# The opening of a mixture-of-experts attention stage in another order, on 8 cores of Trainium2

## The chip, the cores and the metric

The kernel runs on all 8 cores of one Trainium2 chip, each core with its own share of the tokens and no message between cores. The metric is the device time in microseconds of the slowest core, from start to end of one execution.

## What is computed

A perceiver block: cross attention of `x` (64 batches, 32 tokens, 256 features) to a context, linear attention over all tokens, and then the block in which the change lies, a mixture-of-experts attention followed by a two-layer feed-forward. Cut to that block:

```python
def _gate(x, Wsel):                       # 16 heads, 8 experts, the best 2
    s = jax.nn.sigmoid(jnp.einsum('bsd,hed->bhse', x, Wsel))
    _, idx = jax.lax.top_k(s, K)
    return s * jax.nn.one_hot(idx, E, dtype=s.dtype).sum(-2)

def _moe_attn(x, Wq, Wk, Wv, Wo, Wsel_v, Wsel_o):
    q = _rope(jnp.einsum('bsd,hdp->bhsp', x, Wq))
    k = _rope(jnp.einsum('bsd,hdp->bhsp', x, Wk))
    v = jnp.einsum('bsd,bhse,hedp->bhsp', x, _gate(x, Wsel_v), Wv)
    att = jax.nn.softmax(jnp.einsum('bhsp,bhtp->bhst', q, k) / np.sqrt(P), axis=-1)
    o = jnp.einsum('bhst,bhtp->bhsp', att, v)
    return jnp.einsum('bhsp,bhse,hepd->bsd', o, _gate(x, Wsel_o), Wo)
...
src = _layernorm(x)
src = _ln(src + _moe_attn(src, ...), ln1_g, ln1_b)
src = _ln(src + relu(src @ W1 + b1) @ W2 + b2, ln2_g, ln2_b)
return x + src
```

## The kernel before

Each core computes 256 tokens of the output: two tiles (`OWN` = 2) of 128 tokens. Engines are called PE (TensorE), DVE (VectorE), ACT (ScalarE), POOL (GpSimd) and SP (SyncE, which here only issues DMAs). Every engine has its own hand-written program, and they meet only at semaphores; the order in which an engine's calls are written is the order in which it works. So an instruction that waits holds back everything written after it on its engine.

`perceive` (until about 491 us) does the two attention stages ahead. Its PE program ends with `turn_own_o` and `project_own_out` (L1234) for each own tile, DVE then adds the result to `x` and takes its mean and variance. An all-engine barrier follows in `build`, and then `mixture_attention` begins.

`mixture_attention` works through 4 quarters of 4 heads, and in each quarter through the two tiles: 8 steps u = 0 to 7 of 4 heads h each. Weights are wanted in a high and a low part, since products of float32 accuracy are made of three fast ones: ACT rounds the raw weights (`round_wo` L1430, `round_wqk`, `round_wv`), and POOL or DVE subtracts to get the low part (`split_wo` L1439, `split_wqk`, `split_wv`). The first quarter's query, key and value weights are split already in `perceive`; those of the output, `wo`, are loaded when the stage opens. POOL makes the 4 splits of `wo` of the first quarter itself. Afterwards a load of the next quarter's weights waits on SP until the split has freed the raw buffer.

The opening, which is what stands ahead of step 0, goes so. `inverse_deviation_vector` (L48) finds 1/sqrt(var) on DVE, with one root on ACT. DVE's `normalize` (L1660) writes each tile twice, to `xn` (one buffer for both tiles) and to `src`. PE's `turn_xn` (L1834) transposes a tile into half a PSUM bank, `turned_x`, the same half for both tiles. ACT's `copy_x` (L1584) copies it to `xnT` and rounds it to `x_hi`; DVE's `split_x` (L1719) makes `x_lo`. Only then may the second tile be turned. On ACT `round_wo(0, 0)`, which waits for a DMA of this stage, stands ahead of both `copy_x`. PE's `project_gates` (L1857) makes, for each tile, the logits of all 4 quarters (256 columns), ACT's `gate_exps` (L1589) takes the exponentials, and the second tile waits for the first tile's exponentials, since both use one part of a bank. DVE then chooses the two best experts of the first quarter in a chain of small operations (`sigmoids`, `find_best`, `lowest_of_best`, `take_out_first`, `keep_gates`, L1681 to L1717), in which the two parts of `rope_products` (L1724) are inserted. PE's `project_qk` (L1842) makes the queries and keys of a step in two parts (s, L1852) of 12 matmuls in the same bank, so the second waits for the first part's `rope_products`. POOL's `rotate` (L1532) adds the products, and `score` (L1865) needs both parts. `project_v` (L1881) makes one head's values of all experts in 6 matmuls; heads alternate between the two banks `vbank`.

In a step DVE runs the softmax (`softmax_front` L1735, `softmax_back`) and the gating of values (`gate_v` L1751), PE turns the attention matrix (`turn_att` L1877), sums values (`sum_v`), turns and projects the gated output (`turn_o`, `project_out`), and POOL gates the output (`gate_o` L1540). In the first two steps DVE also finds the gates of the other three quarters (`later_gates`).

`keep_warm` (L33) transposes an identity matrix into a bank that is not read, so that PE isn't idle; `WARM_TURNS_...` (L1350) are the counts of such turns, those in `step` being `WARM_TURNS_ATT`, before and behind the first `turn_att`.

```python
def keep_warm(nc, g, bank, turns):
    for _ in range(turns):
        nc.tensor.transpose(bank[:, 0:P], g.ident[:, :], g.ident[:, :])
```

## Time and profile before

| what | us |
|---|---|
| median of 3 runs | 690.04 (686.54 to 743.44) |
| the profiled execution | 687.73 |
| its span, first to last instruction of the slowest core (core 4) | 686.0 |
| spans of the 8 cores | 679.6 to 686.0 |
| PE busy in the span | 629.5 (92%) |
| DVE busy in the span | 465.7 (68%) |
| ACT, POOL busy in the span | 402.9 (59%), 360.4 (53%) |

The span is that of core 4, and 1.73 us of the execution's time lie around it. Of the 40 slices of the span, 17.15 us each, PE is busy for 0.9 or more in nearly all until 463 us, and for 0.6 to 0.8 in the five from there to 549 us (0.8 and 0.6 in the last ones of the kernel). The granted clock is 0.9 or more in all slices but two, 0.7 and 0.6 between 480 and 514 us. The change lies there.

### The profile page before, as it was taken

To read this page: it belongs to the slowest core of one execution; us is meant where nothing else is said; L and a number is where in the kernel's file an instruction comes from. 1 tells how busy PE (TensorE), PEld (TensorE's weight loads), DVE (VectorE), ACT (ScalarE), POOL (GpSimd) and SP (SyncE) were. 2 spreads that over 40 slices of the span, in tenths; PEclk is the share of its full clock that TensorE was granted. 3 is DMA by queue.
4 is the path that set the end of the run, shared out by engine and by line. 5 is a ranking of instruction groups with operands and counts; after the bars stand their busy time and mean duration, and the time that the engine had idled before them with its cause. 6 is when DMAs were issued, how large, how long until landed. Compare 5 with 4: busy or idle time off the path is not lost. (4 is left out here: it accounts for less than half of the span.)

```text
span 686.0 us, 23741 instructions; the slowest of 8 cores (679.6 to 686.0 us)
## 1 busy us (share of the span) xinstructions
PE 629.5 (92%) x9718; PEld 563.4 (82%) x9718; DVE 465.7 (68%) x1013; ACT 402.9 (59%) x901; POOL 360.4 (53%) x564
## 2 busy tenths in 40 slices
PE   3989999999999999999999999997678899999886
PEld 3879899898988998989989988886566788888676
DVE  2555675665675756666667665569549998888766
ACT  2657767767667676677776766644431353535341
POOL 5564564564573644645646655144027568786340
PEclk9999999999999999999999999999769999999999
DMA  7352222322223222222221211000184134331000
GB/s 177 68 105 67 66 74 69 97 75 66 75 51 96 76 64 51 58 52 59 50 68 43 59 43 43 13 7 1 31 303 132 62 105 173 118 130 63 1 1 16
DMA packets 42539, 49.85 MB, mean 73 GB/s; under 512 B 24184, under 2 KB 27964, under 8 KB 42432
## 3 DMA queue, kind: packets, MB, share of 16 engines
q1 hardware_dynamic: 42432, 48.33, 25.4%
q8 instruction: 79, 1.29, 0.8%
q14 instruction: 28, 0.23, 0.1%
HBM read 45.94 MB, written 0.33 MB: 67 GB/s over the span
## 5 line engine op out<-in xcount | busy, mean ns | idle before, releaser
L402 POOL TENSOR_TENSOR xa_ctx_lo<-xa_ctx_ring,xa_ctx_hi 128x516 fp32r<-128x516 f32 x64 | 82.4, 1288 | 97.7 <-ACT xa_ctx_hi L539 97.7
L565 ACT ACTIVATE xa_probs<-xa_score,xa_neg_max 128x257 f32<-128x257 f32 x256 | 102.7, 483 | 31.8 <-DVE xa_neg_max L736 31.8
L731 DVE SCALAR_TENSOR_TENSOR xa_kT_lo<-xa_kbank,xa_bk,xa_kT_hi 128x258 fp32r<-128x258 f32 x128 | 61.7, 483 | 51.5 <-ACT xa_kT_hi L552 47.8
L740 DVE COPY xa_probsT<-xa_ptrans 128x512 f32<-128x512 f32 x63 | 43.5, 691 | 72.3 <-PE xa_ptrans L1080 71.9
L552 ACT ACTIVATE xa_kT_hi<-xa_kbank,xa_bk 128x258 fp32r<-128x258 f32 x128 | 61.3, 482 | 42.3 <-PE xa_kbank L1046 41.5
L1046 PE MATMUL xa_kbank<-xa_ctx_hi,xa_wk_hi 128*128 128x258 f32 x256 | 79.7, 311 | 6.7 <-issue 3.4
L736 DVE TENSOR_REDUCE xa_neg_max<-xa_score 128x2 f32<-128x514 f32 x128 | 82.0, 681 | 0.2 <-PE xa_score L1072 0.2
L1080 PE MATMUL xa_ptrans<-ident,xa_probs 128*128 128x128 f32 x508 | 76.3, 273 | 1.3 <-DVE xa_lk_lo L768 0.7
L1059 PE MATMUL xa_vbank<-xa_wv_hi,xa_ctx_hi 128*128 128x256 f32 x256 | 77.2, 302 | 0.0
L1046 PE MATMUL xa_kbank<-xa_ctx_hi,xa_wk_lo 128*128 128x258 f32 x256 | 73.5, 287 | 0.0
L1046 PE MATMUL xa_kbank<-xa_ctx_lo,xa_wk_hi 128*128 128x258 f32 x256 | 73.3, 286 | 0.0
L1059 PE MATMUL xa_vbank<-xa_wv_hi,xa_ctx_lo 128*128 128x256 f32 x256 | 71.8, 281 | 0.0
L1059 PE MATMUL xa_vbank<-xa_wv_lo,xa_ctx_hi 128*128 128x256 f32 x256 | 71.7, 280 | 0.0
L558 ACT ACTIVATE xa_v<-xa_vbank 128x512 f32<-128x512 f32 x64 | 38.2, 597 | 43.4 <-PE xa_vbank L1059 43.4
L1080 PEld LDWEIGHTS xa_ptrans<-ident,xa_probs 128*128 128x128 f32 x508 | 58.8, 141 | 1.7 <-issue 0.8
L1543 POOL TENSOR_TENSOR mo_gated_o<-mo_o,mo_gate 128x512 f32<-128x512 f32 x32 | 36.6, 1146 | 42.8 <-ACT mo_o L1604 42.5
L1046 PEld LDWEIGHTS xa_kbank<-xa_ctx_hi,xa_wk_hi 128*128 128x128 f32 x256 | 49.3, 192 | 10.7 <-issue 8.7
L1093 PEld LDWEIGHTS xa_vbank<-xa_v,xa_probsT 128*32 128x32 f32 x4096 | 41.8, 110 | 12.8 <-issue 8.7
L1093 PE MATMUL xa_vbank<-xa_v,xa_probsT 128*32 128x17 f32 x4096 | 48.1, 186 | 3.3 <-issue 3.0
L427 POOL TENSOR_TENSOR xa_last_part<-xa_v_last_rows,xa_probs 128x68 f32<-128x68 f32 x64 | 20.1, 314 | 57.8 <-issue 47.0
L1046 PEld LDWEIGHTS xa_kbank<-xa_ctx_lo,xa_wk_hi 128*128 128x128 f32 x256 | 49.8, 194 | 0.0
L1046 PEld LDWEIGHTS xa_kbank<-xa_ctx_hi,xa_wk_lo 128*128 128x128 f32 x256 | 49.5, 193 | 0.0
(364 smaller groups left out, 1822.3 us busy)
## 6 DMA issues: line engine op xcount, KB each, us to landing
xa_ctx_ring<-in_ctxT SPq DMA_DIRECT2D x64, 258.0 KB, 3.0
mo_wv_raw<-in_mo_wv SPq DMA_DIRECT2D x16, 512.0 KB, 4.2
mo_wo_raw<-in_mo_wo SPq DMA_DIRECT2D x16, 512.0 KB, 4.3
xa_o_rows<-xa_o_part SPq DMA_DIRECT2D x248, 8.0 KB, 1.7
xa_v_last_rows<-v_last_dram SPq DMA_DIRECT2D x64, 34.0 KB
mo_wqk_raw<-in_mo_wqk SPq DMA_DIRECT2D x4, 512.0 KB, 4.6
mo_wv_raw<-in_ff_w SPq DMA_DIRECT2D x4, 512.0 KB, 3.9
x<-in_x SPq DMA_DIRECT2D x14, 128.0 KB, 2.6
```

The costliest lines, as they stand in the source:

```text
L402: nc.gpsimd.tensor_tensor(ctx_lo[:, n % CTX_PARTS], ctx_ring[:, n % BPT], ctx_hi[:, n % CTX_PARTS].bitcast(F32), ALU.subtract).then_inc(ct ...
L552: nc.scalar.activation(kT_hi[:, n % 2, c], kbank[c][:, 0:KEY_COLS], ACT.Identity, bias=bk[:, c:c + 1]).then_inc(k_rounded[c], 1)
L558: nc.scalar.activation(v[:, n % 2, :, :, 0:HEAD_DIM], vbank[:, :].rearrange("p (c h d) -> p c h d", c=CH, h=HEADS), ACT.Copy).then_inc(v_c ...
L565: nc.scalar.activation(probs[:, n % 2, gr], score[:, gr, 0:KEYS], ACT.Exp, bias=neg_max[:, gr:gr + 1]).then_inc(probs_ready, 1)
L731: nc.vector.scalar_tensor_tensor(kT_lo[:, n % 2, c], kbank[c][:, 0:KEY_COLS], bk[:, c:c + 1], kT_hi[:, n % 2, c].bitcast(F32), ALU.add, AL ...
L736: nc.vector.tensor_reduce(neg_max[:, 2 * c:2 * c + 2], score[:, 2 * c:2 * c + 2, 0:KEYS], AX_X, ALU.max, negate=True).then_inc(max_ready, 1)
L740: nc.vector.tensor_copy(probsT[:, 1], ptrans[:, :]).then_inc(pT_copied[1], 1)
L1046: ins = nc.tensor.matmul(kbank[c][:, 0:KEY_COLS], w[:, d, feats], part[:, n % CTX_PARTS, d], start=(k == 0), stop=(k == 5))
L1059: ins = nc.tensor.matmul(vbank[:, c * DIM:(c + 1) * DIM], part[:, n % CTX_PARTS, d, keys], w[:, d], start=(k == 0), stop=(k == 5))
L1080: ins = nc.tensor.transpose(area[:, (2 * kc + gr) * P:(2 * kc + gr + 1) * P], probs[:, n % 2, 2 * c + gr, kc * P:(kc + 1) * P], g.ident[:, :])
L1093: ins = nc.tensor.matmul(heads_out[rows, gr], probsT[:, gr // 2, 2 * kc + gr % 2, rows], v[:, n % 2, kc, GROUP_HEADS * gr + j], start=(kc ...
L1543: nc.gpsimd.tensor_tensor(gated_o[:, h % 2].rearrange("p (e d) -> p e d", e=EXPERTS), o[:, h].unsqueeze(1).to_broadcast([P, EXPERTS, MOE_D ...
```

## The change

It makes these edits, all in the opening except where said:

1. `normalize` writes only `src`; the buffer `xn` is gone, and PE turns the tiles from `src`. Each tile has a PSUM area of its own (`turned_x` is a list: half of `sbank`, half of `vbank[1]`), so neither turn waits for the other.
2. `project_gates` is split. `project_first_gates` makes the first quarter's logits of both tiles (64 columns each) ahead of the queries. `project_later_gates(t)` makes those of the other three quarters (192 columns each) between the first part of the queries and the first head's values, into the two banks `outbank`. ACT's exponentials are split in the same way.
3. On ACT both `copy_x` and the first exponentials stand ahead of `round_wo(0, 0)`.
4. On PE `project_v(0)` stands between the two parts of `project_qk`, and the turns that kept PE busy behind each part become 6 ahead of the scores.
5. POOL makes two of the four splits of `wo` behind `rotate`, and the third and fourth within step 0; the two memsets (into which the biases of the feed-forward are loaded later) move there too, and on SP the bias loads move behind the weight loads of all quarters.
6. The counts of turns: 12 new ones at the end of `perceive`; 9 become 20 at the start; (9, 3) become (4, 6) behind the turns of the tiles; (16, 12) become (10, 6) around the first `turn_att`.

```diff
+            keep_warm(nc, g, ptrans, WARM_TURNS_DRAIN)
...
-WARM_TURNS_START, WARM_TURNS_X, WARM_TURNS_QK, WARM_TURNS_ATT, WARM_TURNS_END = 9, (9, 3), 6, (16, 12), 8
+WARM_TURNS_START, WARM_TURNS_X, WARM_TURNS_QK, WARM_TURNS_ATT, WARM_TURNS_END, WARM_TURNS_DRAIN = 20, (4, 6), 6, (10, 6), 8, 12
...
-        turned_x = sbank[:, DIM:]
-        gate_logits = obank[:, DIM:DIM + QUARTERS * GATE_COLS]
         vbank = [bank(f"mo_vbank{i}") for i in range(2)]
+        turned_x = [sbank[:, DIM:], vbank[1][:, 0:DIM]]
...
+        first_logits = obank[:, DIM:DIM + OWN * GATE_COLS]
+        later_logits = [z[:, 0:(QUARTERS - 1) * GATE_COLS] for z in outbank]
...
+                    if first and h > 0:
+                        if h < 3:
+                            split_wo(pool, nc.gpsimd, 0, h + 1)
+                        else:
+                            for raw in (g.ff_b1_raw, g.ff_b2_raw):
+                                ins = nc.gpsimd.memset(raw, 0.0)
+                            ins.then_inc(g.ff_zeroed, 1)
...
-            split_wo(pool, nc.gpsimd, 0, 0)
             for part in range(2):
                 rotate(0, part)
-            for h in range(1, QHEADS):
+            for h in range(2):
                 split_wo(pool, nc.gpsimd, 0, h)
...
+            for t in range(OWN):
+                copy_x(t)
+            first_gate_exps()
             round_wo(act, 0, 0)
             for t in range(OWN):
-                copy_x(t)
-            for t in range(OWN):
-                gate_exps(t)
+                later_gate_exps(t)
...
             def normalize(t):
-                if t > 0:
-                    dve.wait_ge(xn_transposed, t)
-                ins = None
-                for to in (xn[:, :], g.src[:, t]):
-                    made = nc.vector.tensor_scalar(to, g.x[:, t], g.mean_var[:, t, 0:1], g.rstd[:, t:t + 1], ALU.subtract, ALU.mult)
-                    if ins is None:
-                        ins = made.then_inc(xn_ready, 1)
+                nc.vector.tensor_scalar(g.src[:, t], g.x[:, t], g.mean_var[:, t, 0:1], g.rstd[:, t:t + 1], ALU.subtract, ALU.mult).then_inc(xn_ready, 1)
...
             def turn_xn(w):
                 pe.wait_ge(xn_ready, w + 1)
-                if w > 0:
-                    pe.wait_ge(x_split, w)
...
-            for t in range(OWN):
-                project_gates(t)
-            for part in range(2):
-                project_qk(0, 0, part)
-                keep_warm(nc, g, gbank, WARM_TURNS_QK)
-            for h in range(2):
-                project_v(h, h, 0)
+            project_first_gates()
+            project_qk(0, 0, 0)
+            for t in range(OWN):
+                project_later_gates(t)
+            project_v(0, 0, 0)
+            project_qk(0, 0, 1)
+            project_v(1, 1, 0)
+            keep_warm(nc, g, gbank, WARM_TURNS_QK)
             score(0, 0)
```

How the order on PE changes where the two stages meet, before (`ident` is the identity, L36 the turns of `keep_warm`, `mo_wsel` the gate weights):

```order
L1237 MATMUL xa_score<-la_wo,xa_xnT 128x256 x2
L103 UNCONDITIONAL_BRANCH
L1832 UNCONDITIONAL_BRANCH
L36 MATMUL mo_gbank<-ident 128x128 x9
L1839 MATMUL mo_sbank<-ident,mo_xn 128x128 x2
L36 MATMUL mo_gbank<-ident 128x128 x9
L1839 MATMUL mo_sbank<-ident,mo_xn 128x128 x2
L36 MATMUL mo_gbank<-ident 128x128 x3
L1862 MATMUL mo_obank<-mo_wsel,mo_xnT 128x256 x4
L1852 MATMUL mo_qkbank<-mo_x_hi,mo_wqk_hi 128x256
```

and the same place now:

```order
L1237 MATMUL xa_score<-la_wo,xa_xnT 128x256 x2
L36 MATMUL xa_ptrans<-ident 128x128 x12
L103 UNCONDITIONAL_BRANCH
L1836 UNCONDITIONAL_BRANCH
L36 MATMUL mo_gbank<-ident 128x128 x20
L1841 MATMUL mo_sbank<-ident,src 128x128 x2
L36 MATMUL mo_gbank<-ident 128x128 x4
L1841 MATMUL mo_vbank<-ident,src 128x128 x2
L36 MATMUL mo_gbank<-ident 128x128 x6
L1863 MATMUL mo_obank<-mo_wsel,mo_xnT 128x64 x4
L1854 MATMUL mo_qkbank<-mo_x_hi,mo_wqk_hi 128x256
```

Twelve turns stand ahead of the branch that leads to the barrier, and the gate matmuls ahead of the queries have 64 columns in place of 256. The rest of the gates comes behind the queries' first part, with the first head's values; this is the order now, from the last matmul of that part to the first of the second part:

```order
L1854 MATMUL mo_qkbank<-mo_x_hi,mo_wqk_lo 128x256
L1868 MATMUL mo_outbank<-mo_wsel,mo_xnT 128x192 x4
L1894 MATMUL mo_vbank<-mo_wv_hi,mo_x_hi 128x512
L1894 MATMUL mo_vbank<-mo_wv_lo,mo_x_hi 128x512
L1894 MATMUL mo_vbank<-mo_wv_hi,mo_x_lo 128x512
L1894 MATMUL mo_vbank<-mo_wv_hi,mo_x_hi 128x512
L1894 MATMUL mo_vbank<-mo_wv_lo,mo_x_hi 128x512
L1894 MATMUL mo_vbank<-mo_wv_hi,mo_x_lo 128x512
L1854 MATMUL mo_qkbank<-mo_x_hi,mo_wqk_hi 128x256
```

Before, six turns stood in that gap, and both heads' values came behind the second part.

POOL from the opening into step 1, before (`mo_wo_lo`, `mo_wqk_lo` and `mo_wv_lo` are splits, `mo_qk` is `rotate`, `mo_gated_o` is `gate_o`):

```order
L1570 MEMSET ff_b_raw 128x512
L1570 MEMSET x 64x512
L1441 TENSOR_TENSOR mo_wo_lo<-mo_wo_raw,mo_wo_hi 128x1024
L1537 TENSOR_TENSOR mo_qk<-mo_same,mo_cross 128x2x128 x4
L1441 TENSOR_TENSOR mo_wo_lo<-mo_wo_raw,mo_wo_hi 128x1024 x3
L1543 TENSOR_TENSOR mo_gated_o<-mo_o,mo_gate 128x512 x2
L1452 TENSOR_TENSOR mo_wqk_lo<-mo_wqk_raw,mo_wqk_hi 128x1024
L1543 TENSOR_TENSOR mo_gated_o<-mo_o,mo_gate 128x512 x2
L1436 TENSOR_TENSOR mo_wv_lo<-mo_wv_raw,mo_wv_hi 128x1024
```

and now:

```order
L1539 TENSOR_TENSOR mo_qk<-mo_same,mo_cross 128x2x128 x4
L1442 TENSOR_TENSOR mo_wo_lo<-mo_wo_raw,mo_wo_hi 128x1024 x2
L1545 TENSOR_TENSOR mo_gated_o<-mo_o,mo_gate 128x512
L1442 TENSOR_TENSOR mo_wo_lo<-mo_wo_raw,mo_wo_hi 128x1024
L1545 TENSOR_TENSOR mo_gated_o<-mo_o,mo_gate 128x512
L1442 TENSOR_TENSOR mo_wo_lo<-mo_wo_raw,mo_wo_hi 128x1024
L1453 TENSOR_TENSOR mo_wqk_lo<-mo_wqk_raw,mo_wqk_hi 128x1024
L1545 TENSOR_TENSOR mo_gated_o<-mo_o,mo_gate 128x512
L1567 MEMSET ff_b_raw 128x512
L1567 MEMSET x 64x512
L1545 TENSOR_TENSOR mo_gated_o<-mo_o,mo_gate 128x512
L1437 TENSOR_TENSOR mo_wv_lo<-mo_wv_raw,mo_wv_hi 128x1024
```

Two splits of `wo` and the memsets now stand between the outputs that POOL gates in step 0.

## Rows read from the trace of the kernel before

**Rows 1.** Spans and granted clock of two of the eight cores.
```profile
core 2: 684.9 us, clock 0.973
...
core 4: 686.0 us, clock 0.975
```

**Rows 2.** Core 4 in stretches: busy us (instructions) of PE, PEld, DVE, ACT, POOL, clock, DMA, GB/s.
```profile
540.00:560.00 20.00, 18.48 (x196) 15.29 (x196) 19.23 (x33) 8.38 (x15) 9.43 (x10) 0.91 0.14 35
560.00:580.00 20.00, 20.00 (x226) 16.78 (x224) 17.99 (x25) 7.70 (x15) 17.79 (x10) 1.00 0.57 205
```

**Rows 3.** Core 4, timeline of all engines, 489 to 505 us.
```profile
489.38 1.13 PE L1237 MATMUL xa_score<-la_wo,xa_xnT 128*128 128x256 f32 x4 [0.47 <-ACT xa_xnT L609]
...
493.33 0.96 DVE L53 TENSOR_SCALAR var_eps<-mean_var 128x2 f32<-128x2 f32 x1 [1.61 <-PEq L2267]
...
495.56 0.41 DVE L1665 TENSOR_SCALAR mo_xn<-x,mean_var,rstd 128x256 f32<-128x256 f32 x1
...
498.57 1.06 ACT L1432 ACTIVATE mo_wo_hi<-mo_wo_raw 128x1024 fp32r<-128x1024 f32 x1 [2.52 <-DMA mo_wo_raw<-in_mo_wo]
...
500.77 0.66 PE L1839 MATMUL mo_sbank<-ident,mo_xn 128*128 128x128 f32 x2 [2.13 <-DVE mo_x_lo L1721]
...
504.34 2.05 PE L1862 MATMUL mo_obank<-mo_wsel,mo_xnT 128*128 128x256 f32 x4 [0.56 <-ACT mo_gate_exp L1591]
```

**Rows 4.** Core 4, two stretches of 4 us.
```profile
496.00:500.00 4.00, 2.61 (x11) 2.21 (x11) 1.03 (x3) 1.48 (x4) 0.30 (x1) 0.50 1.00 342
...
516.00:520.00 4.00, 2.09 (x38) 1.81 (x25) 3.52 (x6) 0.31 (x1) 4.00 (x2) 1.00 0.28 74
```

**Rows 5.** Core 4, timeline of DVE from the first gates to the second scores.
```profile
506.84 0.23 DVE L1686 TENSOR_SCALAR mo_gate_den<-mo_gate_exp 128x128 f32<-128x128 f32 x1 [4.26 <-ACT mo_gate_exp L1591]
...
508.98 0.69 DVE L1731 TENSOR_TENSOR mo_same<-mo_qkbank,mo_rope_same 128x512 f32<-128x512 f32 x1 [0.27 <-PE mo_qkbank L1852]
...
512.54 0.68 DVE L1731 TENSOR_TENSOR mo_same<-mo_qkbank,mo_rope_same 128x512 f32<-128x512 f32 x1
...
515.58 2.33 DVE L1717 TENSOR_TENSOR mo_gate<-mo_equal,mo_sigmoid 128x128 f32<-128x128 f32 x1
517.83 0.28 DVE L1738 TENSOR_REDUCE mo_row_max<-mo_sbank 128x4 f32<-128x128 f32 x1
...
531.35 0.28 DVE L1738 TENSOR_REDUCE mo_row_max<-mo_sbank 128x4 f32<-128x128 f32 x1
```

**Rows 6.** Core 4, timeline of PE, 510 to 521 us.
```profile
510.41 0.36 PE L1852 MATMUL mo_qkbank<-mo_x_hi,mo_wqk_hi 128*128 128x256 f32 x1 [0.82 <-DVE mo_cross L1731]
...
512.45 0.48 PE L1888 MATMUL mo_vbank<-mo_wv_hi,mo_x_hi 128*128 128x512 f32 x1
...
515.44 0.75 PE L1873 MATMUL mo_sbank<-mo_qk 32*32 32x32 f32 x64
516.13 1.97 PE L36 MATMUL mo_gbank<-ident 128*128 128x128 f32 x16
520.31 0.33 PE L1879 MATMUL mo_sbank<-ident,mo_att 128*128 128x128 f32 x1 [2.21 <-DVE mo_att L1749]
```

**Rows 7.** Core 4, timeline of POOL, 515 to 529 us.
```profile
515.36 7.13 POOL L1441 TENSOR_TENSOR mo_wo_lo<-mo_wo_raw,mo_wo_hi 128x1024 fp32r<-128x1024 f32 x3
522.56 1.04 POOL L1543 TENSOR_TENSOR mo_gated_o<-mo_o,mo_gate 128x512 f32<-128x512 f32 x1
...
527.71 1.04 POOL L1543 TENSOR_TENSOR mo_gated_o<-mo_o,mo_gate 128x512 f32<-128x512 f32 x1
```

**Rows 8.** Core 2, timeline of DVE over the same steps.
```profile
492.50 0.96 DVE L53 TENSOR_SCALAR var_eps<-mean_var 128x2 f32<-128x2 f32 x1 [1.61 <-PEq L2267]
...
510.34 0.68 DVE L1731 TENSOR_TENSOR mo_same<-mo_qkbank,mo_rope_same 128x512 f32<-128x512 f32 x1
...
515.63 0.28 DVE L1738 TENSOR_REDUCE mo_row_max<-mo_sbank 128x4 f32<-128x128 f32 x1
...
530.02 0.28 DVE L1738 TENSOR_REDUCE mo_row_max<-mo_sbank 128x4 f32<-128x128 f32 x1
```

More of the change, by code:

```diff
@@ L1522, in _ @@
                     load_wo(sp, q, h)
+            sp.wait_ge(g.ff_zeroed, 1)
+            for row in (0, 32):
+                for j in range(2):
+                    at = P // 2 * j + row
+                    sp.dma_start(g.ff_b1_raw[at:at + 1, :], io["ff_b1"][j:j + 1]).then_inc(g.ff_biases_loaded, 16)
+                for t in range(OWN):
+                    sp.dma_start(g.ff_b2_raw[row:row + 1, t * DIM:(t + 1) * DIM], io["ff_b2"]).then_inc(g.ff_biases_loaded, 16)
             for h in range(QHEADS):
```

45 lines of the change are left out of this document (21 added, 24 removed).

## The prediction

> **What bounds the kernel now.** I began with the spans of the cores, since the slowest makes the time: core 4 at 686.0 us, core 2 at 684.9 [rows 1]. The cores don't meet, so a gain counts only as far as the next core allows. The slices of the page show the change's place as the one where PE is busy least and its clock is down. The table by stretches then shows what carries a gain to the end: from 560 us on PE is busy for 20.00 of 20 us, while from 540 to 560 DVE leads with 19.23 against 18.48 [rows 2]. Nothing in either waits for a fixed moment: weights are loaded when a split frees a buffer, and that moves along. So what the opening gains reaches the end, unless DVE or POOL gets more to do in the first two steps.
>
> In the timeline I measured the opening of core 4 as one chain: from the first DVE operation of the stage (493.33) to the second part of the rope products (512.54), 19.21 us [rows 3, 5]. After that both kernels do the same: second part, rotation, scores. Three things fill the 19.21. ACT stands at the rounding of `wo` until its DMA is there, 498.57, with 2.52 us of that idle, and both copies of x are behind it; the second tile is turned only at 500.77, after PE waited 2.13 us for the first tile's split [rows 3]. The second gates wait for the first tile's exponentials and end at 506.4 [rows 3], so DVE's selection begins at 506.84 [rows 5]. And the clock is 0.50, the lower of its two levels, 1.2 GHz, from 496 to 500 [rows 4]: four gate matmuls take 2.05 us.
>
> **The opening after the change, step by step.** Time t runs from the first DVE operation, at the full clock.
> - DVE writes tile 0 at 2.23 as before (495.56 less 493.33) [rows 3], tile 1 some 0.35 later. One turn takes 0.12 us (16 in 1.97) [rows 6], so 20 turns end at 2.4; PE turns tile 0 at about 2.7 (an estimate: 0.45 behind the start of the DVE operation of 0.41).
> - Two transposes 0.25, four turns 0.5: tile 1 is turned at 3.45. ACT's copy follows at 3.95, its rounding ends at 4.6, DVE's split at 5.05. Both copies are now free of the DMA.
> - Six turns, then the first gates, from 4.4. Two tiles took 2 x 2.05 us at half the clock with 256 columns [rows 3]; at the full clock with 64 that is 2 x 2.05 / 2 / 4 = 0.5 as a lower bound, and 2.05, the columns saving nothing, as an upper one. Eight weight loads remain, so I take 0.9, nearer to the lower end: t = 5.3.
> - Exponential 0.45: DVE's selection begins at 5.75. The first rope part follows 508.98 - 506.84 = 2.14 us later, of which 0.27 was waiting for PE: t = 7.6. The second follows by 512.54 - 508.98 = 3.56 us of DVE's own work [rows 5]: t = 11.2.
> - PE beside it: 12 matmuls of a query part take 2.04 less six turns, about 1.4 (510.41 to 512.45), a head's values at most 1.5 (two heads in 512.45 to 515.44) [rows 6]. So the first part ends at 6.7, the later gates (2 x 2.05 / 2 x 3/4 = 1.5) at 8.25, values 9.7, second part 11.1. PE and DVE meet, and the later gates cost nothing; without the cover of DVE's chain they would cost their 1.5.
>
> That is 11.2 in place of 19.21: **8.0 us less** on core 4. The extra write of `xn` that goes was beside PE's work and counts nothing.
>
> **What the rest costs.**
> - Twelve turns before the barrier, 1.4 us. PE's last matmuls end at 490.5 and the next stage begins at 493.33 [rows 3]; 491.9 is still 1.4 ahead of it, but PE now arrives late among the engines. Bounds 0 and 1.4; I take 0.2.
> - POOL. In step 0 it gates outputs at 522.56 (T + 10.0, with T the second rope part) and, the third, at 527.71 (T + 15.2); a gating takes 1.04, a split 7.13 / 3 = 2.38 [rows 7]. Now gating, split, gating, split, split of the next queries, gating follow in a row: 10.0 + 2 x 1.04 + 3 x 2.38 = T + 19.2, 4.0 later. Behind it wait PE's `turn_o`, and behind that on PE `project_out`, the next `turn_att` and the next queries. The two splits that went from the opening free nothing there: POOL was done with all of them at 522.49, 0.07 ahead of the first gating. DVE is busy nearly all this while with other heads (19.23 of 20 us further on [rows 2]), so only a part should be felt. It also loses an operation on two SBUF operands to each POOL split: `keep_gates`' last took 2.33 us against some 0.3 for others of its size, from just behind the split's start at 515.36 until the end of its first 2.38 us [rows 5, 7]. The `find_best` of the later gates now falls into such a split. Bounds 0 and 4.0, value 0.8.
> - Fewer turns round the first scores. PE waited 2.21 us for the attention with 16 turns behind the scores, at a full clock [rows 4, 6]; six fewer make it 2.2 + 6 x 0.12 = 2.9 us. On core 2 the steps from the first maximum to the second took 530.02 - 515.63 = 14.39 us, on core 4 531.35 - 517.83 = 13.52 [rows 5, 8]; I read the 0.87 as a stretch at the lower clock (core 2's mean clock is 0.973 against 0.975, [rows 1]). Bounds 0 and 0.9, value 0.5.
> - The next core. Core 2's opening took 510.34 - 492.50 = 17.84 us [rows 8], and gains 6.6, so it would end at 678.3 against core 4's 678.0: 0.3 lost.
> - The bias loads wait on SP behind all weights, and one engine wants them two steps from the end; weight loads of the second quarter are issued 2 to 3 us sooner. Nothing, either way.
>
> Sum: -8.0 + 0.2 + 0.8 + 0.5 + 0.3 = -6.2. The profiled execution took 687.73 with a span of 686.0; that gives a span of 679.8 and a time of **681.5**. The profiled execution lies 2.3 below the median of the runs, 690.04, and 1.2 above the fastest; I forecast a fast execution and don't scale to the median. A measurement of this kernel tells about 2% from no change, and 6.2 us is 0.9%.
>
> **A rule on turns.** In 516 to 520 PE did scores and turns alone, 2.09 us busy, and the granted clock stayed at 1.00 [rows 4]. By the Trainium skill (TensorE: Matmul & The Clock Gate, Part 4: PE-mode transpose) a transpose does not count as work in the way a matmul does when the clock is chosen, which speaks against an opening that leans on 42 turns. The row doesn't refute it, since the scores are matmuls; it is the third rival below.
>
> **Rivals.**
> 1. *Given back in the first steps.* The opening gains its 8.0, but PE's queue makes the whole 4.0 us of POOL's delay felt, and the clock drops on every core: 687.73 - 8.0 + 0.2 + 4.0 + 0.9 + 0.3 = 685.1. For it: everything on PE is in order behind `turn_o`. Against: DVE leads there and is busy with other heads.
> 2. *More than forecast.* POOL's delay is hidden and the clock holds: 687.73 - 8.0 + 0.3 = 680.0, or 679 if the first gates take 0.5.
> 3. *The turns hold no clock: slower.* The place is PE's queue ahead of tile 0. At half clock 20 turns take 4.7 us instead of 2.4, so tile 0 is turned at t = 4.8 and not 2.7, and each later piece on PE doubles: tile 1 at 6.3, first gates 8.3 to 10.1, first query part 12.9, later gates 16.0, values 18.9, second part 21.7, against 19.2 before. So 687.73 + 2.5 + 0.2 + 0.8 + 0.9 = 692.1, slower by 0.6%. It decides from an opening that stays at half clock beyond t = 17 or so; if the clock comes back midway, the gain is 3 to 5 us and the time that of the first rival. For it: the kernel before was at half clock here in spite of 21 turns [rows 4]. Against: those had idle time between them, waiting for the DMA and the splits, which is gone.
> 4. *The change doesn't do what it says*: another engine is last into each step, and the opening stays at 17 us or more. Against: every wait in the chain above is named. It would give about 687.
>
> **How the numbers follow.** Forecast, 679 to 684: 0.62. First rival, 684 to 687, with the clock that comes back midway: 0.20. Second, below 679: 0.08. Third: 0.05. Fourth: 0.05. The range that leaves out 2 in 10 goes from 677.5 to 686.5. Faster by over 2% would need 14 us, over two thirds of the opening: 0.04. Slower by over 2% needs far more than the third rival's price: 0.02. Within 2%: 0.94.
>
> **What would show it.** The profile after should have: copies of x right behind the turns and ahead of `wo`; clock 1.00 in the stretches of the opening; the second rope part about 11.2 us behind the first DVE operation; the rope parts still 3.56 apart; the third gating of POOL at T + 19; the next maxima 13.5 to 15.3 us behind the first ones; spans of all cores within 3 or 4 us. The prediction is wrong if the opening takes over 14 us, if the two first steps lose more than 3 us, or if the gain at the second scores isn't there at the end.

## The result, and the profile after

| | before | after |
|---|---|---|
| median of the runs, us | 689.47 (686.54 to 743.44, 4 runs) | 680.25 (679.13 to 680.55, 4 runs) |
| profiled execution / span of its slowest core | 687.73 / 686.0 (core 4) | 679.13 / 677.3 (core 6) |
| first DVE operation of the stage, slowest core | 493.33 | 490.92 |
| from it to the second rope part, same core | 19.21 | 10.44 |
| from the first maximum to the second | 13.52 | 15.82 |
| mean of eight cores: the same two | 17.71, 13.73 | 10.44, 14.87 |

The ratio is 0.9887, 95% interval 0.9868 to 0.9905; 743.44 is a disturbed execution, in which one die was slow (so was one of 10 to 16 on later occasions), and no ratio here counts such executions. This is the one comparison made on the first occasion. The same changed kernel ran again among the experiments, on another occasion: 692.62 there, ratio 1.0076 (1.0048 to 1.0104). So there are two questions: why the first result came so near the forecast, and why it didn't come back.

The spans by core of the execution after, with its granted clock:

```profile
core 4: 677.1 us, clock 0.986
...
core 6: 677.3 us, clock 0.989
```

The slowest core is 0.2 us above the next. In [rows 1] the clock was 0.975; here it is 0.989. The opening, core 6, from the timeline of all engines:

```profile
490.92 2.37 PE L36 MATMUL mo_gbank<-ident 128*128 128x128 f32 x20 [1.58 <-PEq L2274]
490.92 0.17 DVE L53 TENSOR_SCALAR var_eps<-mean_var 128x2 f32<-128x2 f32 x1 [1.68 <-PEq L2274]
...
493.13 0.38 PE L1841 MATMUL mo_sbank<-ident,src 128*128 128x128 f32 x2
...
493.55 0.39 ACT L1591 ACTIVATE mo_xnT<-mo_sbank 128x256 f32<-128x256 f32 x1 [0.71 <-PE mo_sbank L1841]
...
494.66 1.00 PE L1863 MATMUL mo_obank<-mo_wsel,mo_xnT 128*128 128x64 f32 x8
...
496.01 0.23 DVE L1690 TENSOR_SCALAR mo_gate_den<-mo_gate_exp 128x128 f32<-128x128 f32 x1 [0.69 <-ACT mo_gate_exp L1596]
...
496.94 1.46 PE L1868 MATMUL mo_outbank<-mo_wsel,mo_xnT 128*128 128x192 f32 x8
497.09 1.06 ACT L1433 ACTIVATE mo_wo_hi<-mo_wo_raw 128x1024 fp32r<-128x1024 f32 x1 [1.11 <-DMA mo_wo_raw<-in_mo_wo]
...
497.79 0.68 DVE L1735 TENSOR_TENSOR mo_same<-mo_qkbank,mo_rope_same 128x512 f32<-128x512 f32 x1
...
501.36 0.68 DVE L1735 TENSOR_TENSOR mo_same<-mo_qkbank,mo_rope_same 128x512 f32<-128x512 f32 x1
```

Where [rows 3] had ACT at `wo` for 2.52 us with both copies of x behind it, the copy now starts at 493.55, 2.63 behind the stage's start, and the wait for the DMA (1.11, at 497.09) stands behind everything that the chain needs. Gates 1.00, selection at 5.09, rope parts at 6.87 and 10.44. And one row differs that the change doesn't touch: `L53` takes 0.17 us where it took 0.96 in [rows 3].

Stretches of core 6; the columns are busy us (instructions) of PE, PEld, DVE, ACT and POOL, then granted clock, DMA share and GB/s:

```profile
494.00:498.00 4.00, 4.00 (x35) 4.00 (x34) 2.74 (x7) 2.05 (x5) 0.00 (x0) 1.00 1.00 320
498.00:502.00 4.00, 4.00 (x26) 3.58 (x25) 3.83 (x10) 2.67 (x6) 1.50 (x2) 1.00 0.77 203
...
510.00:514.00 4.00, 4.00 (x19) 2.46 (x18) 2.86 (x5) 1.17 (x2) 1.97 (x2) 0.50 1.00 358
560.00:600.00 40.00, 40.00 (x451) 33.48 (x449) 34.57 (x56) 18.50 (x35) 31.26 (x20) 1.00 0.42 143
```

The opening is at 1.00, the 2.4 GHz level, where [rows 4] had 0.50, and PE is busy for all of it. The loss is behind it: from 510 to 514 the clock is at its lower level, 1.2 GHz, after PE had waited 2.86 us for the attention. The first step on the same core:

```profile
504.36 2.32 DVE L1721 TENSOR_TENSOR mo_gate<-mo_equal,mo_sigmoid 128x128 f32<-128x128 f32 x1
...
506.61 0.28 DVE L1742 TENSOR_REDUCE mo_row_max<-mo_sbank 128x4 f32<-128x128 f32 x1
...
509.09 0.47 PE L1885 MATMUL mo_sbank<-ident,mo_att 128*128 128x128 f32 x1 [2.86 <-DVE mo_att L1753]
...
510.79 1.06 ACT L1449 ACTIVATE mo_wqk_hi<-mo_wqk_raw 128x1024 fp32r<-128x1024 f32 x1 [0.91 <-DMA mo_wqk_raw<-in_mo_wqk]
...
511.73 0.63 PE L1894 MATMUL mo_vbank<-mo_wv_lo,mo_x_hi 128*128 128x512 f32 x1
...
514.17 0.69 DVE L1759 TENSOR_TENSOR mo_gated_v<-mo_vbank,mo_gate 128x512 f32<-128x512 f32 x1 [1.25 <-PE mo_vbank L1894]
...
518.67 2.42 POOL L1453 TENSOR_TENSOR mo_wqk_lo<-mo_wqk_raw,mo_wqk_hi 128x1024 fp32r<-128x1024 f32 x1
...
521.04 1.46 DVE L1702 TENSOR_TENSOR mo_equal<-mo_sigmoid,mo_top 128x384 f32<-128x384 f32 x1
521.04 1.05 POOL L1545 TENSOR_TENSOR mo_gated_o<-mo_o,mo_gate 128x512 f32<-128x512 f32 x1
...
522.43 0.28 DVE L1742 TENSOR_REDUCE mo_row_max<-mo_sbank 128x4 f32<-128x128 f32 x1
```

The gate multiply still takes 2.32 beside POOL's split (2.33 in [rows 5]); the values matmuls take 0.63 in place of 0.39, and DVE waits 1.25 us for them at 514.17; DVE's `mo_equal` of the later gates takes 1.46 beside POOL. The third gating is at 521.04, 19.7 behind the second rope part (501.36).

**Where the time went, slowest core against slowest core.** The opening is the stretch from the stage's first DVE operation to the second rope part; the maxima are the `mo_row_max` operations that begin DVE's work on a step's scores. Start of the stage -2.41, opening -8.77, second rope part to first maximum -0.04, first to second maximum +2.30, the rest +0.22: -8.70, which is 686.0 to 677.3. In means over eight cores: -1.61, -7.27, -0.04, +1.14, +0.19, in all -7.59. The first term isn't the change's: the cores were already 1.13 ahead in the mean 30 us before the stage and 1.68 ahead 4 us before it, in code that the change doesn't touch, and in the second run of the same kernel the stage began at 491.23 in the mean, against 491.42 before and 489.81 here. The change itself is the other four, **-6.0 us** in the mean of the cores and -6.3 from slowest core to slowest.

### The profile page after: what moved, and what is told of

Its sections match the earlier page's. It is cut to its first block and busy times, and to the rows that moved or that the text cites. A ratio compares the mean times of both kernels' runs of the same rounds, so it can differ in the third digit from the quotient of the medians.

```text
span 677.3 us, 23760 instructions; the slowest of 8 cores (673.7 to 677.3 us)
## 1 busy us (share of the span) xinstructions
PE 624.1 (92%) x9729; PEld 559.5 (83%) x9729; DVE 465.8 (69%) x1011; ACT 403.6 (60%) x902; POOL 360.8 (53%) x564
## 3 DMA queue, kind: packets, MB, share of 16 engines
q8 instruction: 79, 1.29, 0.8%
```

## The experiments

Times from the stage's first DVE operation on are written t; "the step" is from the first maximum to the second (13.52 on core 4 before, 14.59 to 14.61 on six cores after, 15.58 and 15.82 on cores 4 and 6). Each stands against the kernel before on the same chip. Of the line that holds all counts of turns, the diffs of experiments 1, 8 and 9 show only the counts that change; a line of dots is a cut.

**1. The turns around the attention.** The changed kernel with as many as before.

```diff
-WARM_TURNS_ATT = (10, 6)
+WARM_TURNS_ATT = (16, 12)
```

> The changed kernel with the 16 and 12 turns of before around the first turn of the attention. In the changed kernel six cores took 14.6 us from the first maximum to the second, cores 4 and 6 took 15.6 and 15.8, the kernel before 13.52 on most. Clock theory (the cut from 16 to 10 turns lets the clock fall and makes the whole loss): 13.5 us on most cores, 14.4 at most on one or two. POOL theory (the two splits of the output weights and their clash with a DVE operation make the loss): 14.6 stays, whatever the clock does. Both: about 14.1 on cores whose clock holds. The opening stays at 10.44 us in each.

678.87 (before: 687.21, one run each). On five cores the clock stayed at 1.00 and the step took 14.25 to 14.27; where it fell it took 14.59 to 15.04. So the changed kernel, whose clock fell on every core, is behind these five by 0.34 on six cores and by 1.3 and 1.6 on the two others, and 0.74 (14.26 less 13.52) is something else. It stands on core 4, whose clock held, in the timeline of DVE and POOL:

```profile
504.44 0.28 DVE L1742 TENSOR_REDUCE mo_row_max<-mo_sbank 128x4 f32<-128x128 f32 x1
...
515.99 2.38 POOL L1453 TENSOR_TENSOR mo_wqk_lo<-mo_wqk_raw,mo_wqk_hi 128x1024 fp32r<-128x1024 f32 x1
...
517.49 1.29 DVE L1702 TENSOR_TENSOR mo_equal<-mo_sigmoid,mo_top 128x384 f32<-128x384 f32 x1
...
518.71 0.28 DVE L1742 TENSOR_REDUCE mo_row_max<-mo_sbank 128x4 f32<-128x128 f32 x1
```

`mo_equal` has two SBUF operands and takes 1.29 us here. The same operation of the kernel before, core 4:

```profile
530.87 0.56 DVE L1698 TENSOR_TENSOR mo_equal<-mo_sigmoid,mo_top 128x384 f32<-128x384 f32 x1
```

In experiment 1 it ends some 0.4 behind the end of POOL's split of the queries (515.99 + 2.38 = 518.37). The difference is 0.73: all of the 0.74.

The 0.34 goes the same way. On the six cores POOL's split of the queries ends 14.26 us behind the first maximum and `mo_equal` at 14.67 to 14.69; on the five cores of experiment 1 the split ends at 13.91 to 13.93 and `mo_equal` at 14.33 or 14.34. So the step ends when POOL's row of gatings and splits ends, and that row begins when ACT has copied the first head's output: at 4.43 on the five cores, at 4.66 to 4.88 on the six. On four of the six the clock is down when PE turns the attention (the turn takes 0.47 us in place of 0.33). On the two others, cores 0 and 2, it falls only about 1 us later, but ACT waits 0.73 and 0.79 us for the DMA of the next queries' weights, ahead of its copy. Core 5 of experiment 10, the changed kernel again, has neither: its clock falls behind the turn too, ACT's copy is at 4.39, and the step took 14.20:

```profile
522.11 2.39 POOL L1453 TENSOR_TENSOR mo_wqk_lo<-mo_wqk_raw,mo_wqk_hi 128x1024 fp32r<-128x1024 f32 x1
...
524.00 0.92 DVE L1702 TENSOR_TENSOR mo_equal<-mo_sigmoid,mo_top 128x384 f32<-128x384 f32 x1
```

On the slowest core, 6, it is another matter: DVE itself waits 1.25 and 0.56 us there, comes to `mo_equal` only at 14.43, and is then held by POOL's third gating.

**2 and 3. POOL's order undone.** All four splits of `wo` behind `rotate` and the memsets at POOL's start; then the same with (16, 12) turns.

```diff
+            for raw in (g.ff_b1_raw, g.ff_b2_raw):
+                ins = nc.gpsimd.memset(raw, 0.0)
+            ins.then_inc(g.ff_zeroed, 1)
             for part in range(2):
                 rotate(0, part)
-            for h in range(2):
+            for h in range(QHEADS):
                 split_wo(pool, nc.gpsimd, 0, h)
...
-                    if first and h > 0:
...
```

> The changed kernel with POOL's order of before, but for the first split: the memsets at the start, all four splits of the output weights behind the rotations, none in step 0. POOL theory: from the first maximum to the second 13.5 us on cores whose clock holds. Clock theory: 14.6 stays. Both: 14.0, since the DVE operation that took 1.15 to 1.46 us beside a split takes 0.56 again, and the stretch at the lower clock stays. And a second question: in the changed kernel DVE writes the normalized tile 1.44 us behind its first operation, before 1.77 or 2.23; if the memsets beside that operation are the cause, 1.77 or 2.23 come back here and the opening becomes 10.8 or 11.2 us; if the removed second write or the turns are, it stays at 10.44.

> Both edits together, 16 and 12 turns and POOL's old order. If clock and POOL are all there is, 13.52 us from the first maximum to the second on most cores, as before the change. If something else came in with the change (the later gates' exponentials, the bias loads), it stays above 13.8.

679.75 and 681.95 (one run each). The step took 14.83 to 14.86 (core 1: 15.14), with the clock fallen on all cores, and 14.84 to 14.88, even on cores 1, 6 and 7 with the clock at 1.00 (cores 3 and 5: 15.90 and 15.85). I had expected 13.52 or 14.0: missed, and the fault is in my undoing. Before, one split stood ahead of the rotations and three behind; here are four, and core 6 shows what that does:

```profile
504.59 9.46 POOL L1442 TENSOR_TENSOR mo_wo_lo<-mo_wo_raw,mo_wo_hi 128x1024 fp32r<-128x1024 f32 x4
...
507.07 0.28 DVE L1738 TENSOR_REDUCE mo_row_max<-mo_sbank 128x4 f32<-128x128 f32 x1
...
512.05 2.22 DVE L1686 TENSOR_SCALAR mo_gate_den<-mo_gate_exp 128x384 f32<-128x384 f32 x1
```

The splits run to 514.05, 6.98 behind the first maximum, and `mo_gate_den` of the later gates (0.35 alone, on core 6 after) now falls into them and takes 2.22. One clash was traded for another. This pair says that POOL's place costs DVE time by what it collides with, not by how late POOL is. The second question of experiment 2 is answered too: with the memsets at the start the openings took 10.52 or 10.98, not 10.44 (experiment 6 has the memsets alone).

**4. ACT's order alone**, in the kernel before.

```diff
-            round_wo(act, 0, 0)
             for t in range(OWN):
                 copy_x(t)
             for t in range(OWN):
                 gate_exps(t)
-            for h in range(1, QHEADS):
+            for h in range(QHEADS):
                 round_wo(act, 0, h)
```

> The kernel before with one part of the change alone: on ACT the copies of x and the exponentials stand ahead of the rounding of the output weights. Theory that the DMA's wait is what made the openings differ (15.99 to 19.21 us over the cores): all cores within 1 us of each other at 15 to 16.5 us, where the clock is low, and the slowest core some 3 us shorter. Rival, the single area and the chain through it decide: no core under 15.9 and the spread stays. What is left to the 10.44 of the changed kernel then belongs to the two areas, the smaller first gates and the clock.

688.5 (before: 687.21). The openings took 14.96 to 17.71, mean 16.87 against 17.71: 0.8 of the 7.3. The selection does begin earlier (t = 7.94 to 9.85; before 10.66 to 13.51), by 2.9 in the mean, but 2.0 of that is lost again. POOL's first split, which now comes when DVE selects, is met at once. Core 4:

```profile
506.39 2.36 POOL L1441 TENSOR_TENSOR mo_wo_lo<-mo_wo_raw,mo_wo_hi 128x1024 fp32r<-128x1024 f32 x1 [9.90 <-ACT mo_wo_hi L1432]
...
506.97 1.93 DVE L1697 TENSOR_TENSOR mo_equal<-mo_sigmoid,mo_top 128x128 f32<-128x128 f32 x1
...
508.83 0.68 DVE L1730 TENSOR_TENSOR mo_same<-mo_qkbank,mo_rope_same 128x512 f32<-128x512 f32 x1
```

1.93 us for an operation that takes 0.29 (508.41 on core 4 before). On this core the clock is 0.50 from t = 2 to 7 and back at 1.00 from 8 to 14; then PE, which has waited for the late rope products, does the second query part at 0.50, and rope part to rope part takes 4.43 in place of 3.57. Both expectations missed: the cores lie 2.75 apart, not 1, and two openings are under 15.9. So the DMA wait was truly ahead of the chain, and taking it alone is worth little: three limits, the DMA, the clock and POOL's split, stood one behind the other.

**5. The turns of before in the opening** of the changed kernel, none at the end of `perceive`.

```diff
-WARM_TURNS_START, WARM_TURNS_X, WARM_TURNS_QK, WARM_TURNS_ATT, WARM_TURNS_END, WARM_TURNS_DRAIN = 20, (4, 6), 6, (10, 6), 8, 12
+WARM_TURNS_START, WARM_TURNS_X, WARM_TURNS_QK, WARM_TURNS_ATT, WARM_TURNS_END, WARM_TURNS_DRAIN = 9, (9, 3), 6, (10, 6), 8, 0
```

> The changed kernel with the turns of before in the opening: 9 at the start, 9 and 3 behind the tiles, none at the end of the stage ahead (the 10 and 6 in step 0 stay). Theory that the turns hold the clock: the granted clock falls to 0.5 in the opening on most cores, each piece on PE doubles until it comes back, and the opening takes 14 to 17 us instead of 10.44. Rival, the waits that went were what lowered the clock, and the new turns are idle work: the clock stays at 1.00 and the opening takes 10.4 to 11.3. The step from first to second maximum is as in the changed kernel, 14.6 or more.

The opening took 11.45 to 13.15, mean 12.10: between the two forecasts. The clock fell and came back within it. Core 2:

```profile
492.00:496.00 4.00, 4.00 (x20) 4.00 (x20) 0.92 (x3) 1.32 (x4) 0.00 (x0) 0.50 0.99 297
496.00:500.00 4.00, 4.00 (x27) 4.00 (x26) 2.47 (x6) 1.56 (x3) 0.00 (x0) 0.79 1.00 287
500.00:504.00 4.00, 4.00 (x25) 3.57 (x24) 3.63 (x9) 3.17 (x4) 1.49 (x2) 0.96 0.99 58
560.00:600.00 40.00, 40.00 (x471) 33.73 (x464) 31.67 (x47) 16.77 (x31) 25.22 (x19) 0.81 0.37 120
```

The turns are worth 1.7 us of the opening; the order, the two areas and the place of the memsets are the larger part. The time was 693.56 for another reason: all eight cores stand at a granted clock of 0.81, between the two levels, from the end of the opening to the end of the kernel (last row), and the part behind the third maximum takes 145.4 to 146.6 us where it took 133.5. None of the expectations had this, and experiments 6, 7 and 8, run on the same occasion, have it too.

**6. The memsets back at POOL's start.**

```diff
+            for raw in (g.ff_b1_raw, g.ff_b2_raw):
+                ins = nc.gpsimd.memset(raw, 0.0)
+            ins.then_inc(g.ff_zeroed, 1)
...
-                    if first and h > 0:
-                        if h < 3:
-                            split_wo(pool, nc.gpsimd, 0, h + 1)
-                        else:
...
+                    if first and 0 < h < 3:
+                        split_wo(pool, nc.gpsimd, 0, h + 1)
```

> The changed kernel with the two memsets alone back at POOL's start. With the second experiment's answer (the first DVE operation waits for a memset), DVE writes the normalized tile at 1.77 or 2.23 us instead of 1.44, and the opening takes 10.5 to 11.0 us. The step from first to second maximum: 14.6 as in the changed kernel, or less by up to 0.1, since the memsets stand at its end there.

As expected: the tiles are written at t = 1.77 or 2.23 (1.44 in the changed kernel) and the opening takes 10.52 or 10.98. Core 1, POOL and DVE:

```profile
488.16 0.53 POOL L1574 MEMSET ff_b_raw<- 128x512 f32 x1 [16.61 <-POOLq L2272]
...
488.20 0.96 DVE L53 TENSOR_SCALAR var_eps<-mean_var 128x2 f32<-128x2 f32 x1 [1.68 <-PEq L2272]
488.62 0.52 POOL L1574 MEMSET x<- 64x512 f32 x1
```

`L53` works on 128x2 numbers and takes 0.96 us; it ends when the second memset does (489.14 and 489.16). On core 0 it took 0.51 and ended with the first. So each memset that it meets holds it. The opening loses less than `L53` does, 0.54 for the 0.79 here and 0.08 for the 0.34 on core 0, since PE's 20 turns end only at t = 2.2 and cover the rest. PE on core 1, which turns the tile at t = 2.70 where the changed kernel does at 2.21:

```profile
490.90 0.33 PE L1839 MATMUL mo_sbank<-ident,src 128*128 128x128 f32 x1 [0.33 <-DVE src L1669]
```

The step took 14.14 to 14.21 on five cores, for the reason given under experiment 1: ACT's copy stands at 4.27 to 4.39. The times, 689.65 and 691.09, have cores 4 and 5, and cores 2 to 5, at the 0.81.

**7. The later gates ahead of the queries.**

```diff
-            project_qk(0, 0, 0)
             for t in range(OWN):
                 project_later_gates(t)
+            project_qk(0, 0, 0)
```

> The changed kernel with the later quarters' gates ahead of the first part of the queries. They take PE some 1.2 to 1.5 us (8 instructions in the changed kernel's trace). If PE and DVE meet at the first rope part, as in my working, the queries end late: the opening 10.44 + 0.7 = 11.1 to 11.3 us. Rival, DVE has slack there: 10.44 stays. The exponentials of the first quarter are not touched, so DVE's selection begins at 5.09 in either.

First rope part at t = 7.52, second at 11.08, as expected: 0.64 more. The later gates take PE 1.46 us, and only 0.64 of it is felt, so PE was some 0.8 us ahead of DVE there: DVE does bound the opening in the changed kernel, and the later gates cost nothing where they are. (690.62, cores 6 and 7 at 0.81.)

**8 and 9. A better place for the splits.** Three splits behind `rotate`, so that the clash falls on neither operation; the fourth and the memsets behind the third gating; 30 and 10 turns. Run twice, on two chips.

```diff
-WARM_TURNS_ATT = (10, 6)
+WARM_TURNS_ATT = (30, 10)
...
-            for h in range(2):
+            for h in range(3):
                 split_wo(pool, nc.gpsimd, 0, h)
...
-                    if first and h > 0:
+                    if first and h == 3:
+                        split_wo(pool, nc.gpsimd, 0, 3)
+                        ... (the memsets)
```

> A version that should beat the changed kernel: 30 and 10 turns around the first turn of the attention; three splits of the output weights behind the rotations, as before the change, and the fourth with the memsets behind the third gating of step 0. Experiments 2 and 3 put four there, which made a DVE operation wait 2.22 us; three end at 4.66 us behind the first maximum and cost nothing in the kernel before. Expected: opening 10.44, clock 1.00 through step 0, first to second maximum 13.5 to 13.9 us (0.3 for the fourth split, which ends 0.3 behind the start of the DVE operation on two SBUF operands). Against the changed kernel 0.8 us less on six cores and up to 2 on the others, so 678 to 680 us. If the loss is not in these two, 14.6 stays.

> The version with three splits and 30 and 10 turns again, beside the changed kernel. Theory A: it falls in or not as the changed kernel does. Theory B, its added turns bring it on: 688 to 692 us again while the changed kernel stays at 680. Without the 0.81 its span would be 674 to 677 us, 1 to 2 less than that of the changed kernel.

On the cores without the 0.81 the step took 13.48 to 13.50 (expected: 13.5 to 13.9), but for one with 14.52, where ACT waits 2.06 us for the DMA of the queries' weights. These cores ended at 670.4 to 678.7 us. With the turns and the splits both seen to, the step is what it was before the change, as 14.60 = 13.52 + 0.74 (the clash) + 0.34 (POOL's later start) would have it. But the time was 690.16 (12 runs, ratio 1.0035, 1.0017 to 1.0053), and on the second chip 691.40 (11 runs, 1.0036, 1.0018 to 1.0053): in every execution some cores, two to eight, were at 0.81 behind the opening and ended at 684.4 to 694.0.

**10. The changed kernel again**, nothing edited.

> The changed kernel itself once more, since experiments 5, 6, 8 and 9 showed a granted clock of 0.81 from the first steps to the end on two, four or eight cores, with 144 to 147 us from the third maximum to the end instead of 133.6, while the kernel before, run beside them, took 686.4 to 689.2. Theory A, a denser opening brings this lower clock on and any kernel with it can fall in: some or all executions at 688 to 692 us, with 0.81 on some cores in the profile. Theory B, it belongs to the edits of those four: 679 to 681 us as measured first, no core at 0.81.

692.62 (691.76 to 693.72, 5 runs; before 687.24, 16 runs), ratio 1.0076, 1.0048 to 1.0104: slower than before by 0.8%. Opening 10.43 to 10.60 and the step 14.20 to 15.58, as in the first result; cores 2, 3, 6 and 7 ended at 687.6 to 690.3, cores 0, 1, 4 and 5 at 673.8 to 679.7. Core 2 in stretches:

```profile
496.00:500.00 4.00, 4.00 (x27) 3.74 (x27) 3.83 (x9) 2.81 (x5) 1.39 (x2) 1.00 0.54 187
500.00:504.00 4.00, 3.24 (x53) 2.63 (x54) 3.79 (x10) 1.08 (x2) 1.92 (x4) 0.86 0.40 133
560.00:600.00 40.00, 40.00 (x403) 33.58 (x401) 31.79 (x45) 15.94 (x29) 24.88 (x18) 0.81 0.35 119
600.00:640.00 40.00, 40.00 (x412) 33.73 (x412) 31.67 (x49) 18.24 (x37) 21.95 (x17) 0.81 0.24 80
```

The 0.81 sets in 8.7 to 10.7 us behind the stage's first DVE operation on these four cores, while PE is busy without a pause. From 560 to 600 PE is as busy as in the first result and does 403 matmuls where that did 451. The part behind the third maximum takes 144.3 to 145.5 on the four against 133.4 to 133.6 on the others, and the second to the third maximum 0.3 to 0.9 more. That is the whole of the 12 us.

**11. POOL's splits behind DVE's selection.** POOL waits until the first gates are ready; 20 and 10 turns; the third split behind the third gating, the fourth behind the fourth.

```diff
+            pool.wait_ge(gates_ready, 1)
             for h in range(2):
                 split_wo(pool, nc.gpsimd, 0, h)
...
-                    if first and h > 0:
+                    if first and h == 3:
+                        split_wo(pool, nc.gpsimd, 0, 2)
+                        ... (the memsets)
+                    if u == 1 and h == 0:
+                        split_wo(pool, nc.gpsimd, 0, 3)
```

> The changed kernel with 20 and 10 turns, and POOL's first two splits of the output weights held until DVE's last gate operation is done; the third stands with the memsets behind the third gating, the fourth behind the fourth. The last gate operation took 2.33 us beside a split and should take 0.3 to 0.7 alone: the first maximum 14.1 to 14.3 us behind the stage's first operation instead of 15.69 (PE's scores, which end 14.1 behind it, then decide). Lock theory, so. Rival, the operation is slow by itself: 2.33 stays and the first maximum is at 15.7 or later. From first to second maximum 13.5 to 14.3, as the second split, which now ends later, meets the softmax's multiplication.

The first maximum came at t = 14.14 in place of 15.69, as expected: the gate multiply takes 0.29 and meets no split. Most of it was lost in the steps behind. Core 2:

```profile
522.56 2.40 POOL L1442 TENSOR_TENSOR mo_wo_lo<-mo_wo_raw,mo_wo_hi 128x1024 fp32r<-128x1024 f32 x1
...
523.12 2.26 DVE L1708 TENSOR_TENSOR mo_ranked<-mo_equal,mo_rank 128x384 f32<-128x384 f32 x1
...
524.92 2.69 POOL L1437 TENSOR_TENSOR mo_wv_lo<-mo_wv_raw,mo_wv_hi 128x1024 fp32r<-128x1024 f32 x1
...
526.00 2.03 DVE L1712 TENSOR_TENSOR mo_first_best<-mo_ranked,mo_top 128x384 f32<-128x384 f32 x1
```

The second to the third maximum takes 22.66 to 23.11 in place of 21.30: on core 2 1.37 more, since one more operation, `mo_first_best`, falls into a split and takes 2.03 in place of 0.56. `mo_ranked` is beside a split in every kernel here, and took 2.25 before the change too (at 534.99 on core 4), a loss of the same kind that no experiment took away. 692.39 (4 runs), ratio 1.0081 (1.0060 to 1.0103), with six cores at 0.81.

**12. Pauses in PE's first projections.** If the dense opening brings the 0.81, an opening with pauses should not. Both query parts come first, then the values, then the scores, the later gates in the place of the six turns; ACT makes their exponentials behind the roundings.

```diff
...
             project_qk(0, 0, 0)
-            for t in range(OWN):
-                project_later_gates(t)
-            project_v(0, 0, 0)
             project_qk(0, 0, 1)
+            project_v(0, 0, 0)
             project_v(1, 1, 0)
-            keep_warm(nc, g, gbank, WARM_TURNS_QK)
             score(0, 0)
+            for t in range(OWN):
+                project_later_gates(t)
```

> The changed kernel with the pauses of before on PE in the opening: after the first gates both parts of the queries, then both heads' values, then the scores, and the later quarters' gates only behind the scores, in place of six turns; on ACT their exponentials stand behind the roundings of the output weights. Nothing of this is on the chain that sets the opening (DVE decides from 6.87 us on), so the opening stays 10.44 and the first maximum 15.7. PE rests 0.6 to 2 us ahead of the second query part, where the changed kernel runs matmuls without a pause from the first gates to the second head's values, 7.5 to 8 us at the full clock, and where the 0.81 begins. Density theory: no core goes to 0.81, the third maximum to the end is 133.6 on all, and the executions take 677 to 681 us. Rival, the 0.81 comes from what all variants share (the full clock in the opening, the stage starting early) or from the chip's condition: some cores at 0.81 again, 688 to 693 us. A mixture of both sorts of executions would say that the pause lowers a chance only. Step 0: 14.2 to 14.6 us, or 14.6 with the clock fallen.

680.87 (678.11 to 683.33, 6 runs; before 688.08, 10 runs), ratio 0.9887, 0.9852 to 0.9923, on the chip of experiments 9 to 11, and no core at 0.81 in any of the six. Core 0:

```profile
496.00:500.00 4.00, 4.00 (x38) 4.00 (x37) 1.91 (x6) 1.83 (x7) 0.00 (x0) 1.00 1.03 264
500.00:504.00 4.00, 1.88 (x17) 1.71 (x16) 3.83 (x9) 3.19 (x4) 1.44 (x2) 1.00 0.78 269
560.00:600.00 40.00, 40.00 (x449) 33.97 (x448) 34.87 (x55) 18.31 (x34) 31.81 (x21) 1.00 0.38 126
```

The stage begins at 494.33 on this core, so 500 is t = 5.7: PE is busy 1.88 of the 4 us from there on, where core 2 in experiment 10 was busy for 4.00 of the same 4 (496.05 to 500.05). The pauses have a price that I hadn't expected: on cores 5 and 7 the clock fell to 0.50 behind the first one, and their openings took 11.08 and 10.95 (10.43 or 10.44 on the others). The step took 14.10 to 14.13 on all eight cores, though on three of them the clock fell within it. The gain of the first result is back, and this fits the density of the opening as the cause. It isn't proof: the unchanged kernel didn't run on quite this occasion (experiments 9 to 11 ran some minutes ahead), and in the first result it had as dense an opening (4.00 of 4 us from 494 to 502) without the 0.81.

## Why the forecast came out, and where it didn't

The forecast was 681.5 for 680.25 and -6.2 for a change that is worth -6.0 to -6.3, but partly because misses cancelled, and it doesn't hold for the repetition. It was made from a profiled execution, and against the one after, 679.13, it is 2.4 too high: the start of the stage, which it left alone, came 2.41 sooner.

- *The chain of the opening* (11.2, measured 10.44 on all eight cores): the order was right, the DMA wait gone, both tiles free of each other, and DVE's own 3.56 between the rope parts kept (3.57). First gates 1.00 (0.9), later ones 1.46 (1.5). The step that failed is "DVE writes tile 0 at 2.23 as before": `L53`'s 0.96 in [rows 3] was not its own length but the wait for the memsets, and the tile is written at 1.44. I had priced their move at nothing; by experiment 6 it is worth 0.54 of an opening in which `L53` meets both, of the 0.76 that the term missed. The other 0.2 is many small roundings up between tile 0 and the rope parts.
  The Trainium skill (SBUF — State Buffer, Who interferes with whom) has a DVE `tensor_scalar` in a two-port mode and GpSimd block each other fully; the 0.96 against 0.17 agrees.
- *The barrier* (0.2): from DVE's last addition of `perceive` to `L53` 2.78 us, against 2.71 before: 0.07.
- *POOL* (0.8): the size was near, 0.74, the mechanism half. The third gating came at T + 19.7 on core 6 (forecast T + 19.2). PE waited for it, by at most 1.42 us, but DVE, which leads, lost nothing by that: the second to the third maximum took 21.30 to 21.32, as before (21.29 to 21.32). What costs is the lock between POOL and DVE, on `mo_equal`, which the prediction named second.
  The same section of the Trainium skill has a DVE instruction with two SBUF inputs contend with a GpSimd instruction that reads SBUF; 2.32 against 0.29, 1.29 against 0.56 and 2.03 against 0.56 beside a split agree.
- *Fewer turns, clock* (0.5, at most 0.9): mis-sized. The clock fell on every core; the step was 0.34 longer on six of them, 1.57 on the slowest (15.82 less 14.25), over the bound. I had taken the bound from one core, whose stretch at half the clock was short. And I had left out that ACT's wait for a DMA can do the same: cores 0 and 2 lost their 0.34 by it. On core 6 ACT waits 0.91 us for the queries' DMA at 510.79; core 4, whose clock was down as long (0.50 from t = 18 to 24) and whose ACT didn't wait, took 15.58, so the DMA has some 0.24 of the 1.57 at most.
- *The next core* (+0.3): it was the start of the stage, -2.41, that differed, and it isn't the change's. It made good the step's 2.30, by luck.
- *Third rival, turns hold no clock*: fallen, 1.00 on all cores; experiment 5 shows 0.50 with the old turns. The Trainium skill's rule on transposes (TensorE: Matmul & The Clock Gate, Part 4) isn't borne out by these rows: from 490.92 to 494.66 PE did nothing but turns, of the identity and of the two tiles, on core 6, at 1.00. *Fourth rival*: fallen by the chain above. *First rival*: what it named as given back, 4.0 through `turn_o`, didn't come. *Second rival*: its 680.0 is as near to 680.25 as the forecast is, but its mechanism, a step that loses nothing and a clock that holds, is not what happened.
- *The clock of 0.81*: in none of the cases. I had looked at the clock for its two levels only and asked of a denser opening nothing but whether it keeps the higher. The repetition, 692.62, lies 6 us above the range. It is near the third rival's 692.1, but not by that rival's mechanism: the opening took 10.43 to 10.60 at the full clock. The case within 2% (0.94) holds both results.

What stays open: what decides between an execution with and one without the 0.81. The first result (4 runs) and experiments 1 to 3 (one each) were free of it on nearly the same opening; on the next occasion on the chip of experiments 1 to 3, and on a second one, every execution of the dense variants (experiments 5 to 11) had it on some cores. Density in time alone doesn't decide, then; something that differs from one occasion to the next has a part, and no run here separates the two. The kernel before had it in none of the executions that the ratios count on the same occasions.

## What to carry to other kernels

An operation that takes several times its usual length beside another engine's is a cost of the order of instructions; look for such rows (0.96 for 128x2 numbers) ahead of a forecast. Moving the other engine's work can be worth more than taking the wait that looks largest (1.55 us at the first maximum in experiment 11, against 0.8 for ACT's order alone), but only if the new place meets nothing: there 1.37 was lost again one step on. Where a stall is removed, several limits often stand one behind another (ACT's order alone gave 0.8 of 7.3 us), so forecast the chain, not the wait. And a gain from denser work should be measured on another occasion and another chip before it is believed: here the opening that gains 6 us is also, as far as experiment 12 shows, the one that can bring a clock that takes 12.
